# Two key-row copies and the mixer's normalisation change engines, and the gate projection moves ahead of the mixer output, in an eight-core hybrid layer

## What was changed

The copies of turned keys of heads 1 and 3 go from ScalarE to VectorE. The two halves of `norm(N, ...)` go from VectorE (subtract, multiply) to ScalarE (scale and bias), with a small VectorE operation that makes minus mean times rstd. `g` stands ahead of `o(0)`, `kt(0)` ahead of `low(down,0)`, and all four `kt` ahead of `hu(2,0)`. Further: `k(1,1)`, `blend(4,0)` and `w(0)` move in the start; `v(0,0)` stands ahead of `hu(1,0)` and so ahead of `r(3)`; three warm matmuls are added ahead of `A(5,1)`, two after `upb`, one is taken away ahead of `norm(F,0)`; `hd(2,5)` stands behind `back(1)`. Other steps only change the line of text.

```diff
 START (end)
-    hd(1,2) k(1,0) k(1,1) blend(4,0) mix(4,0) hd(1,3) hd(1,4) hd(1,5) w(0) mix(0,1) k(2,0) k(2,1) blend(0,1)
+    hd(1,2) k(1,0) mix(4,0) hd(1,3) hd(1,4) hd(1,5) k(1,1) blend(4,0) mix(0,1) blend(0,1) k(2,0) k(2,1) w(0)
...
-    A(0,0) hu(0,7) A(1,0) hu(1,0) r(3) A(0,1) hu(1,1) A(1,1) hu(1,2) v(0,0) A(2,0)
+    A(0,0) hu(0,7) A(1,0) v(0,0) hu(1,0) r(3) A(0,1) hu(1,1) A(1,1) hu(1,2) A(2,0)
 MIXER
-    A(4,1) A(5,0) warm(2) warm(2) hu(1,5) hu(1,6) A(5,1) hu(1,7) ga(0) ga(1) A(6,0)
+    A(4,1) A(5,0) warm(2) warm(3) warm(2) hu(1,5) hu(1,6) A(5,1) hu(1,7) ga(0) ga(1) A(6,0)
...
-    hu(2,0) low(down,0) hu(2,1) kt(0) kt(1) kt(2) kt(3) s(0) hu(2,2) s(1) hu(2,3)
-    s(2) hu(2,4) hu(2,5) o(0) o(1) norm(N,0) hu(2,6) hu(2,7) norm(N,1) low(down,1) g gates upb warm(6)
+    kt(0) low(down,0) kt(1) kt(2) kt(3) hu(2,0) hu(2,1) s(0) hu(2,2) s(1) hu(2,3)
+    s(2) hu(2,4) hu(2,5) g o(0) o(1) norm(N,0) low(down,1) gates hu(2,6) hu(2,7) norm(N,1) upb warm(8)
...
-    ao(1) tw(3) warm(13) norm(F,0) hd(2,1) hd(2,2) hd(2,3) hd(2,4) hd(2,5) zt(F,0) warm(4) back(1)
+    ao(1) tw(3) warm(12) norm(F,0) hd(2,1) hd(2,2) hd(2,3) hd(2,4) zt(F,0) warm(4) back(1) hd(2,5)
@@ scalar @@
+            def mixer_normed(hf):
+
+                act.wait_ge(*filled_count(("ga",)))
+                act.wait_ge(*filled_count(("o", hf)))
+                act.wait_ge(*after(shift_ready, hf + 1))
+                for t in (2 * hf, 2 * hf + 1):
+                    nc.scalar.activation(on[:, t, :], bank(("o", hf))[:, (t % 2) * D:(t % 2 + 1) * D], ACT.Identity,
+                                         scale=rstd[:, 0, t:t + 1], bias=shift_n[:, t:t + 1]).then_inc(*one(z_ready["N"]))
...
-                elif kind == "kt":
+                elif kind == "norm" and at[0] == "N":
+                    mixer_normed(at[1])
+                elif kind == "kt" and at[0] % 2 == 0:
                     k_rows(*at)
@@ vector @@
+            def k_rows(h):
+
+                dve.wait_ge(*filled_count(("kt", h)))
+                nc.vector.tensor_copy(kt[:, h, 0:NT - 1, :].rearrange("p c k -> p (c k)"),
+                                      bank(("kt", h))[:, 0:(NT - 1) * P]).then_inc(*one(kt_ready[1]))
...
+                elif kind == "kt" and at[0] % 2:
+                    k_rows(*at)
...
-                        dve.wait_ge(*filled_count(("ga",)))
-                        norm("N", hf, mixer_rows, on)
+                        dve.wait_ge(*after(rs_ready["N"], hf + 1))
+                        sl = slice(2 * hf, 2 * hf + 2)
+                        nc.vector.scalar_tensor_tensor(out=shift_n[:, sl], in0=mv[:, sl, 0], scalar=-1.0, in1=rstd[:, 0, sl],
+                                                       op0=ALU.mult, op1=ALU.mult).then_inc(*one(shift_ready))
```

More of the change, by code:

```diff
@@ L95 @@
     warm(18) norm(A,0) norm(A,1) zt(A,0) zt(A,1) warm(5) mix0(0) mix0(1) low(up,0) low(up,1) low(up,2) low(up,3)
-    low(up,4) low(up,5) xl(0) x5(1,0) x5(2,0) x5(1,1) x5(2,1) blend(1,0) mix(1,0) xl(1) blend(1,1) mix(1,1) warm(4)
-    fin(2) blend(2,0) mix(2,0) blend(2,1) mix(2,1) hd(0,0) hd(0,1) fin(3) blend(0,0) hd(0,2) hd(0,3) x5(0,0) wa
-    x5(3,0) x5(4,0) mix(0,0) hd(0,4) hd(0,5) hd(0,6) hd(0,7) k(0,0) k(0,1) mix(3,0) blend(3,0) hd(1,0) hd(1,1)
-    hd(1,2) k(1,0) k(1,1) blend(4,0) mix(4,0) hd(1,3) hd(1,4) hd(1,5) w(0) mix(0,1) k(2,0) k(2,1) blend(0,1)
@@ L100 @@
-    hd(1,6) hd(1,7) mix(3,1) x5(0,1) mix(4,1) blend(3,1) hu(0,0) w(1) x5(3,1) x5(4,1) blend(4,1) hu(0,1) hu(0,2)
-    w(2) k(3,0) k(3,1) w(3) tree r(0) r(1) hu(0,3) hu(0,4) r(2) hu(0,5) hu(0,6) A(0,0) hu(0,7) A(1,0) hu(1,0)
-    r(3) A(0,1) hu(1,1) A(1,1) hu(1,2)
+    low(up,4) low(up,5) xl(0) x5(1,0) x5(2,0) x5(1,1) x5(2,1) blend(1,0) mix(1,0) xl(1) blend(1,1) mix(1,1)
+    warm(4) fin(2) blend(2,0) mix(2,0) blend(2,1) mix(2,1) hd(0,0) hd(0,1) fin(3) blend(0,0) hd(0,2) hd(0,3)
+    x5(0,0) wa x5(3,0) x5(4,0) mix(0,0) hd(0,4) hd(0,5) hd(0,6) hd(0,7) k(0,0) k(0,1) mix(3,0) blend(3,0)
@@ L103 @@
+    hd(1,0) hd(1,1) hd(1,2) k(1,0) mix(4,0) hd(1,3) hd(1,4) hd(1,5) k(1,1) blend(4,0) mix(0,1) blend(0,1) k(2,0)
+    k(2,1) w(0) hd(1,6) hd(1,7) mix(3,1) x5(0,1) mix(4,1) blend(3,1) hu(0,0) w(1) x5(3,1) x5(4,1) blend(4,1)
+    hu(0,1) hu(0,2) w(2) k(3,0) k(3,1) w(3) tree r(0) r(1) hu(0,3) hu(0,4) r(2) hu(0,5) hu(0,6) A(0,0) hu(0,7)
+    A(1,0) v(0,0) hu(1,0) r(3) A(0,1) hu(1,1) A(1,1)
 """
 MIXER = """
-    v(0,0) A(2,0) hu(1,3) v(0,1) A(2,1) hu(1,4) v(1,0) A(3,0) A(3,1) warm(2) v(1,1) A(4,0) warm(2) A(4,1) A(5,0)
@@ L106 @@
-    warm(2) warm(2) hu(1,5) hu(1,6) A(5,1) hu(1,7) ga(0) ga(1) A(6,0) A(6,1) place A(6,2) warm(2) warm(2) A(6,3)
-    A(7,0) A(7,1) A(7,2) A(7,3) hu(2,0) low(down,0) hu(2,1) kt(0) kt(1) kt(2) kt(3) s(0) hu(2,2) s(1) hu(2,3)
-    s(2) hu(2,4) hu(2,5) o(0) o(1) norm(N,0) hu(2,6) hu(2,7) norm(N,1) low(down,1) g gates upb warm(6)
-    low(down,2) rows low(down,3) ogt(0) tw(0) low(down,4) hd(2,0) ogt(1) low(down,5) back(0) tw(1) tw(2) ao(0)
-    ao(1) tw(3) warm(13) norm(F,0) hd(2,1) hd(2,2) hd(2,3) hd(2,4) hd(2,5) zt(F,0) warm(4) back(1) table(gelu) biases
@@ L111 @@
-    hd(2,6) norm(F,1) hd(2,7) xbf clear_maxes selections
+    hu(1,2) A(2,0) hu(1,3) v(0,1) A(2,1) hu(1,4) v(1,0) A(3,0) A(3,1) warm(2) v(1,1) A(4,0) warm(2) A(4,1)
+    A(5,0) warm(2) warm(3) warm(2) hu(1,5) hu(1,6) A(5,1) hu(1,7) ga(0) ga(1) A(6,0) A(6,1) place A(6,2) warm(2)
+    warm(2) A(6,3) A(7,0) A(7,1) A(7,2) A(7,3) kt(0) low(down,0) kt(1) kt(2) kt(3) hu(2,0) hu(2,1) s(0) hu(2,2)
+    s(1) hu(2,3) s(2) hu(2,4) hu(2,5) g o(0) o(1) norm(N,0) low(down,1) gates hu(2,6) hu(2,7) norm(N,1) upb
@@ L112 @@
+    warm(8) low(down,2) rows low(down,3) ogt(0) tw(0) low(down,4) hd(2,0) ogt(1) low(down,5) back(0) tw(1) tw(2)
+    ao(0) ao(1) tw(3) warm(12) norm(F,0) hd(2,1) hd(2,2) hd(2,3) hd(2,4) zt(F,0) warm(4) back(1) hd(2,5)
+    table(gelu) biases hd(2,6) norm(F,1) hd(2,7) xbf clear_maxes
 """
 FFN = """
-    up(F,0,0) up(F,0,1) zt(F,1) fin(0) fin(1) up(F,0,2) up(F,0,3) up(F,1,0) clear_values up(F,1,1) up(F,1,2)
-    up(F,1,3) dn(F,0,0) dn(F,0,1) dn(F,0,2) dn(F,0,3) norm(B,0) dn(F,1,0) dn(F,1,1) z(0) dn(F,1,2) zt(B,0)
@@ L116 @@
-    dn(F,1,3) proj(0,0,0) norm(B,1) table(exp) proj(0,1,0) warm(8) rot(0,0,low) rot(0,1,low) zt(B,1) warm(5)
-    fold(0,0,low) fold(0,1,low) split(0,0,low) split(0,1,low)
+    selections up(F,0,0) up(F,0,1) zt(F,1) fin(0) fin(1) up(F,0,2) up(F,0,3) up(F,1,0) clear_values up(F,1,1)
+    up(F,1,2) up(F,1,3) dn(F,0,0) dn(F,0,1) dn(F,0,2) dn(F,0,3) norm(B,0) dn(F,1,0) dn(F,1,1) z(0) dn(F,1,2)
+    zt(B,0) dn(F,1,3) proj(0,0,0) norm(B,1) table(exp) proj(0,1,0) warm(8) rot(0,0,low) rot(0,1,low) zt(B,1)
@@ L118 @@
+    warm(5) fold(0,0,low) fold(0,1,low) split(0,0,low)
 """
 ATTENTION = """
[L120 to L128, removed]
@@ L129 @@
-    S(3,b,1) E(2,b,1) S(3,c) V(2,a) E(2,c) turn(3) V(2,b) mlpw(4) divide(1) V(2,c) E(3,a,0) E(3,a,1) sums(2)
-    divide(2) mlpw(5) E(3,b,0) E(3,b,1) V(3,a) wo(0,0) E(3,c) V(3,b) V(3,c) wo(1,0) wo(0,1) table(gelu) sums(3)
-    divide(3)
+    split(0,1,low) proj(0,0,1) proj(0,1,1) z(1) rot(0,0,high) rot(0,1,high) fold(0,0,high) fold(0,1,high)
+    split(0,0,high) split(0,1,high) vb(0) sel(0,0,0) proj(1,0,0) proj(1,1,0) sel(0,1,0) rot(1,0,low)
+    rot(1,1,low) sel(0,0,1) sel(0,1,1) S(0,c) fold(1,0,low) split(1,0,low) sel(1,0,0) fold(1,1,low)
@@ new lines @@
+    split(1,1,low) S(0,a,0) S(0,a,1) sel(1,1,0) sel(1,0,1) xbo S(0,b,0) S(0,b,1) sel(1,1,1) vb(1) turn(0)
+    S(1,a,0) warm(4) E(0,a,0) S(1,a,1) proj(1,0,1) E(0,a,1) proj(1,1,1) rot(1,0,high) rot(1,1,high)
+    fold(1,0,high) E(0,b,0) fold(1,1,high) split(1,0,high) S(1,b,0) E(0,b,1) split(1,1,high) S(1,b,1) V(0,a)
+    S(1,c) E(0,c) sel(2,0,0) sel(2,1,0) sel(2,0,1) sel(2,1,1) turn(1) V(0,b) S(2,a,0) V(0,c) mlpw(0) E(1,a,0)
+    S(2,a,1) E(1,a,1) E(1,b,0) sums(0) mlpw(1) S(2,b,0) E(1,b,1) V(1,a) S(2,b,1) S(2,c) E(1,c) sel(3,0,0)
@@ L132 @@
+    sel(3,1,0) sel(3,0,1) turn(2) sel(3,1,1) V(1,b) divide(0) V(1,c) S(3,a,0) mlpw(2) E(2,a,0) E(2,a,1) sums(1)
+    mlpw(3) S(3,a,1) E(2,b,0) S(3,b,0) S(3,b,1) E(2,b,1) S(3,c) V(2,a) E(2,c) turn(3) V(2,b) mlpw(4) divide(1)
+    V(2,c) E(3,a,0) E(3,a,1) sums(2) divide(2) mlpw(5) E(3,b,0) E(3,b,1) V(3,a) wo(0,0) E(3,c) V(3,b) V(3,c)
+    wo(1,0) wo(0,1) table(gelu) sums(3)
 """
 MLP = """
-    wo(0,2) wo(1,1) wo(1,2) mlpw(6) norm(M,0) warm(9) zt(M,0) norm(M,1) warm(11) up(M,0,0) up(M,0,1) zt(M,1)
@@ L135 @@
[L135 to L138, removed]
+    divide(3) wo(0,2) wo(1,1) wo(1,2) mlpw(6) norm(M,0) warm(9) zt(M,0) norm(M,1) warm(11) up(M,0,0) up(M,0,1)
+    zt(M,1) up(M,0,2) up(M,0,3) mlpw(7) xbm(0) up(M,1,0) up(M,1,1) xbm(1) up(M,1,2) up(M,1,3) dn(M,0,0)
@@ L139 @@
+    dn(M,0,1) dn(M,0,2) dn(M,0,3) norm(G,0) dn(M,1,0) dn(M,1,1) dn(M,1,2) zt(G,0) dn(M,1,3) xbg up(G,0,0)
+    norm(G,1) up(G,0,1) up(G,0,2) zt(G,1) up(G,0,3) dn(G,0,0) up(G,1,0) up(G,1,1) up(G,1,2) up(G,1,3) dn(G,0,1)
+    dn(G,0,2) dn(G,0,3) dn(G,1,0) dn(G,1,1) dn(G,1,2) dn(G,1,3)
 """
@@ L300, in hybrid_kernel @@
         rstd = sb("rstd", [P, 2, NT])
```

(10 more changed lines are left out.)

## The program it belongs to

```python
def layer(x):                                   # per core: x is (512, 256)
    x = x + mixer(layernorm(x))                 # RWKV-like, 4 heads, the part that the change touches
    x = x + butterfly_ffn(layernorm(x))
    x = x + attention_block(layernorm(x))       # 16 heads, then an MLP
    return x + butterfly_ffn(layernorm(x))

def mixer(z):
    r, w, k, v, g = ...                         # five blends of z and its shifted copy, projected
    for t in tokens:                            # h: one 128x64 state per head
        o[t] = r[t] @ (h + bonus * outer(k[t], v[t]))
        h = h * exp(-exp(w[t])) + outer(k[t], v[t])
    mu, var = o.mean(-1), o.var(-1)             # over 256 features
    o = (o - mu) * rsqrt(var + EPS) * gn_w + gn_b
    return (o * (g * sigmoid(g))) @ o_W.T
```

## Baseline

| what | before |
|---|---|
| time, median of 3 | 253.07 us (251.65 to 254.59) |
| profiled execution | time 252.2 us, span of the slowest core 250.4 us |
| spans of the 8 cores | 247.2 to 250.4 us |
| busy: PE, VectorE, ScalarE, GpSimd | 91%, 75%, 49%, 30% |

### Its profile

How to read it: one execution, slowest core, us unless ns; L and a number is a source line. 1 busy time by engine, 2 the same in 40 slices (tenths; PEclk the granted TensorE clock), 3 DMA queues, 4 the chain that set the end, 5 groups by cost and what they waited for, 6 DMA issues and landing times.

```text
span 250.4 us, 6238 instructions; the slowest of 8 cores (247.2 to 250.4 us)
## 1 busy us (share of the span) xinstructions
PE 228.6 (91%) x2557; PEld 168.4 (67%) x2567; DVE 186.6 (75%) x392; ACT 123.2 (49%) x267; POOL 74.7 (30%) x80
## 2 busy tenths in 40 slices
PE   8589999975969699999999999999999899999994
PEld 3235444663558466899958766665546599999994
DVE  0845999998967999995569989889828477359621
ACT  2107799712295936752043846677573275015400
POOL 4268343000000111830114565505592520032000
PEclk9999999999799999999999999999999999999999
DMA  5999600000040018500000000000000000000011
GB/s 159 305 323 335 238 6 1 5 5 3 3 168 8 1 27 270 208 0 3 0 1 3 3 0 3 0 3 0 3 3 0 1 3 0 3 0 0 4 42 42
DMA packets 3388, 13.64 MB, mean 54 GB/s; under 512 B 384, under 2 KB 800, under 8 KB 2720
## 3 DMA queue, kind: packets, MB, share of 16 engines
q1 hardware_dynamic: 3360, 13.25, 15.9%
HBM read 12.72 MB, written 0.52 MB: 53 GB/s over the span
## 4 chain that ended last, share of the span: by engine, by line
PE 59%; DVE 26%; issue 5%; ACT 4%; POOL 3%; DMA 2%; SPq 0%; DVEq 0%; ACTq 0%; POOLq 0%
PE ring L1601 14%; PE ring L1584 12%; PE attn_out L1803 4%; PE ring L1569 3%; DVE stats L1037 3%; PE ring L1754 3%; PE ring L1723 3%; PE ring L1778 3%; PE ring L1708 2%; PE attn_out L1870 2%; DMA cols_ident_twiddles<-in_tables 2%; DVE v_ones L1301 2%; PE ring L1641 2%; PE ring L1736 2%; PE ring L1513 2%
## 5 line engine op out<-in xcount | busy, mean ns | idle before, releaser
L662 POOL TENSOR_TENSOR rstd<-rstd,minus_half 128x2 f32<-128x2 f32 (+1 forms) x12 | 9.4, 781 | 100.0 <-DVE rstd L1043 80.9
L1870 PE MATMUL attn_out<-zeros 128*128 128x512 bf16 x89 | 24.3, 412 | 2.5 <-DVE zeros L1028 1.2
L1241 DVE TENSOR_REDUCE maxes<-ring 128x2 f32<-128x512 f32 (+4 forms) x35 | 24.5, 758 | 1.8 <-PE ring L1736 1.8
L1358 DVE TENSOR_TENSOR hidden_low<-decay_blocks,hidden_high 128x512 fp32r<-128x512 f32 x24 | 19.4, 807 | 0.8
L880 ACT ACTIVATE decay_blocks<-ring,up_bias 128x256 f32<-128x256 f32 x32 | 13.4, 471 | 13.1 <-PE ring L1584 13.1
L1601 PE MATMUL ring<-w_down,hidden_high 128*128 128x256 f32 x64 | 18.2, 284 | 0.0
L1601 PE MATMUL ring<-w_down_low,hidden_high 128*128 128x256 f32 x64 | 18.1, 283 | 0.0
L1601 PE MATMUL ring<-w_down,hidden_low 128*128 128x256 f32 x64 | 18.1, 283 | 0.0
L1584 PE MATMUL ring<-z_t_low,w_up 128*128 128x256 f32 x64 | 17.9, 280 | 0.0
L1870 PEld LDWEIGHTS attn_out<-zeros 128*128 128x128 bf16 x99 | 9.5, 103 | 12.3 <-issue 3.5
L1356 DVE CAST hidden_high<-decay_blocks 128x512 fp32r<-128x512 f32 x24 | 10.8, 450 | 6.1 <-ACT decay_blocks L880 6.1
(11 more groups left out here) (220 smaller groups left out, 667.9 us busy)
## 6 DMA issues: line engine op xcount, KB each, us to landing
w_mlp<-in_wm SPq DMA_DIRECT2D x2, 1024.0 KB, 9.0
w_mlp<-in_w_exp_t SPq DMA_DIRECT2D x1, 1028.0 KB, 12.2
v_ones<-in_w_con SPq DMA_DIRECT2D x1, 1024.0 KB, 14.9
w_attention<-in_w_attn SPq DMA_DIRECT2D x1, 1024.0 KB, 5.6
w_mlp<-in_low_up SPq DMA_DIRECT2D x1, 1016.0 KB, 10.1
w_attention<-in_low_down SPq DMA_DIRECT2D x1, 1016.0 KB, 20.4
x_in<-in_x SPq DMA_DIRECT2D x1, 512.0 KB, 4.5
w_k<-in_wk SPq DMA_DIRECT2D x1, 512.0 KB, 16.3
```

The lines of the kernel that those rows point to most:

```text
L1241: nc.vector.tensor_reduce(maxes[:, t % 2, qt, MAX_ROW[gs[0]]:MAX_ROW[gs[-1]] + 1:step], src, AX_X, ALU.max).then_inc(*one(maxs))
L1358: nc.vector.tensor_tensor(low, src, high.bitcast(F32), ALU.subtract).then_inc(*one(hidden_low))
L1870: mm(obank[0], zeros[:, 0:P], zeros[:, :], start=True, stop=True)
```

## Timing with the edit

The edit saved 0.51% of the run time.

| | before | changed |
|---|---|---|
| time, median of 20 runs each | 253.57 us (251.65 to 255.09) | 252.32 us (250.91 to 253.63) |
| ratio to before, 95% interval | | 0.9949 (0.9932 to 0.9966) |
| span of the slowest core, profiled execution | 250.4 us | 249.8 us |
| spans of the 8 cores, profiled execution | 247.2 to 250.4 us | 246.9 to 249.8 us |

A forecast was written before the change was run, and what follows sets the result against it. Bounds by stage: TensorE and VectorE alternating until about 67 us, then ScalarE's copies, VectorE from 76 us, TensorE from the FFN near 98 us. 253.1 - 1.1 + 0.7 = 252.7 us, stated as 252.6, range 250.6 to 254.4.

The forecast's parts named there:

- The copies of the turned keys: Before the chunk states: last of the four copies ready some 1.5 us sooner, states starting only about 0.7 us earlier.
- the 1.1 us up to the first gating product: Keys and normalisation together: first gating product near 86.05 instead of 87.16 us, 1.1 us earlier.
- the gate's matmuls: On TensorE ahead of the mixer's output: they take most of the states' 0.7 us from the second half's statistics.
- moving the normalisation from VectorE to ScalarE: VectorE sheds two pairs of 0.99 us, gains two tiny operations: nominally 1.7 us, not all kept.
- ScalarE's chain: ScalarE must do gate, both normalisations and affine in a row, 1.07 us per pair, so not all 1.7 us is kept.
- The three added warm matmuls: Ahead of A(5,1): about 1.2 us added on the path, perhaps 0.5 us back in ga, net cost 0.7 us.
- v(0,0) ahead of r(3): In the reordered start, before the scores' levels: taken as neutral in the sum.
- its way to a loss: Added warm matmuls give nothing back and v(0,0) ahead of r(3) delays the levels another 1 us: 254.2 us.
- hd(2,5), one step of the FFN's weight preparation: Behind back(1): first FFN matmul 0.4 us forward, but TensorE then waits for the second half's normalisation: 0.
- the moved k(1,1), blend(4,0) and w(0): The reordered start of the kernel, taken as neutral.

## Afterwards

### Why the prediction was right in its total, and where it was wrong

The prediction was 252.6 us; 252.32 was measured, and the change is faster by 0.51%. Its direction was right. The closeness of the total is in part luck: the prediction started from 253.1 us, the median of three runs, and forecast a gain of 0.5 us; the twenty runs have 253.57 us before and a gain of 1.25 us. Some of its terms missed and made up for each other.

**The main cause.** The copies of the turned keys, two of four moved to VectorE and none left behind other ScalarE work. This part alone, added to the kernel before, took 251.75 us (ratio 0.9956), as good as the whole change (0.9949). The prediction had the mechanism (ScalarE's four copies hold up the chunk states, and the VectorE multiply-adds moved behind them give a part back) and put the states 0.7 us earlier. They came 0.9 us earlier, 8.6 instead of 9.5 us behind the tanh of the gate's first projection, while the last key copy ended 1.9 us earlier.

**The step that failed: what the 1.1 us up to the first gating product is made of.** The prediction held that the gate's matmuls, placed ahead of the mixer's output, take most of the keys' gain from the second half's statistics, and that moving the normalisation from VectorE to ScalarE carries the rest, of nominally 1.7 us. The sum came out: from the tanh of the gate's first projection to the first gating product it takes 19.2 instead of 20.3 us. But the gate's matmuls took 0.06 us, and the keys kept their 0.9 us. With normalisation and gate put back as they were, the kernel took 251.88 us, ratio 0.9953, the same as with them changed, and the stage is 0.1 us longer. VectorE sheds two pairs of 0.99 us, but ScalarE's pair takes 1.02 us and each half must wait for the small VectorE operation that makes its bias (0.71 us before the second), so that ScalarE's chain (normalise, two products, normalise, affine) now ends last and VectorE waits 1.02 us for it. I had named this chain and priced it too low. The Trainium skill's page "ScalarE: Activation LUTs", under "What ACT_TABLE_LOAD costs", gives an activation with immediate scale and bias 186 ns and 0.833 ns per column, 93 ns more for each per-partition operand, and an overlap of 93 ns back to back; the estimate for this pair by it is 1.08 us, and the trace has 1.02.

**What it didn't see: the clock.** Before the change TensorE waited 1.1 to 1.6 us for the first key copy, and behind this wait the granted clock fell from 2.4 to 1.2 GHz on two of eight cores; their 48 state matmuls took up to 3.24 us, against 2.32 on the cores that kept the clock. With the copies split the wait is 0.66 us, and no core of eight lost the clock there. In the changed order this matters more: with the keys alone put back it fell on seven of eight cores and the kernel took 255.39 us, and with six warm matmuls in the wait, the keys still as late, 253.77 us. The Trainium skill, page "TensorE: Matmul & The Clock Gate", Part 1, says that the clock has these two levels, that activity releases the lower one, and that the moment varies from run to run of one kernel; the traces agree, since the fall doesn't follow the length of the wait: in the kernel before two cores lost the clock behind 1.41 us and four kept it behind 1.6 us, and with the keys put back the wait was 1.6 us on all eight and one kept it. The four that kept it had had the lower clock some 11 us earlier. Why it was seven there was not tried. The prediction read the slowest core alone, whose clock was 1.00 at the states.

**The three added warm matmuls: a size that isn't settled.** Predicted: 1.2 us on the path, 0.5 back, 0.7 net. The traces bear out the cost where the clock is low (1.2 us) and show less back: 0.3 us, the gate's first projection taking 1.68 instead of 1.98. Where the clock is high they cost 0.6 us and give nothing back. Without them the kernel took 250.85 us, ratio 0.9891 against 0.9949; that is 1.5 us, but from five runs, and the two intervals together allow anything from 0.6 to 2.4. That they are a loss is shown, that they are twice the term isn't.

**v(0,0) ahead of r(3), taken as neutral.** This moves one projection of the values on TensorE to a place ahead of a projection of `r`, further from the level of the scores, A(2,0), that it stood just ahead of. As its way to a loss the prediction gave it 1 us, and the traces bear that out rather than the 0 of its sum: TensorE's stall in that level grew from 0.92 to 2.06 us (medians of the cores), and behind it the clock was low on 20 of 40 cores with this order and on none of 24 without. With that step alone put back the kernel took 251.43 us, ratio 0.9924 (0.9894 to 0.9954), and the stretch from the decay tree (VectorE's products of decays ahead of the scores) to the gate's tanh was 25.2 instead of 26.5 us; by the ratios it is 0.6 us better, but the intervals overlap. The stalls end 2.1 to 2.9 us after a 16 KB load of instructions has started. In the changed order this load starts 8.2 instead of 7.45 us behind the tree, while the stall begins at 8.6 instead of 8.8: TensorE, it seems, comes to the end of its loaded instructions no later and gets the next ones later. That is a reading of the traces, not a test.

**hd(2,5), one step of the FFN's weight preparation, moved behind the mixer's last addition, predicted 0.** From the first gating product on, the FFN's first matmul did come 0.4 us sooner, and the second half's `z_t_low`, the low part of its normalised rows, 0.2 us later relative to the first half's: 0.2 us kept. The step wasn't tried alone; one warm matmul fewer stands in the same stretch, but VectorE, which makes what that matmul waits for, has one multiply-add less there.

**What stays open.** The stretch behind that, whose steps keep their order, is 0.6 us shorter (142.9 instead of 143.5 us) in the changed kernel and in all five kernels derived from it, and not in the one derived from the kernel before. The FFN's back-to-back matmuls take 282 instead of 284 ns each on average. What does this was not tried; neither were the moved k(1,1), blend(4,0) and w(0), nor the two warm matmuls added behind the gates. The total isn't closed either. In the one profiled execution of each the changed kernel is 2.0 us later at the gate's tanh, counted from the tree, and wins 1.95 us behind it, which leaves nothing of the 1.25 us that twenty runs of the slowest core show. The parts aren't independent: by the ratios the keys are worth 0.44% (1.1 us) alone and 1.3% (3.4 us) in the changed order.

### What to carry to other kernels

A copy that TensorE waits for costs twice: the wait, and the clock behind it if the wait is long enough. Split such copies between engines, and look at all eight cores, since a fall of the clock that the slowest core doesn't show may decide the next version. Ask which copy the wait is for: here it was the first, so the work ahead of it counted as much as the copies themselves. Work moved off a busy engine pays only until the other engine's chain ends last; count that chain with its waits, not its busy time. Warm matmuls put ahead of work that is ready are plain delay, and cost most where the clock is low.

### What the runs showed of the hardware

- A wait of TensorE of about 1.6 us doesn't settle the clock. With 1.59 or 1.60 us four cores of the kernel before kept 2.4 GHz while two with 1.41 us fell to 1.2 GHz; with the old key copies in the changed order seven of eight cores fell behind 1.6 us. Six matmuls on zeros within it (1.24 us for the five of them that the trace has) kept the clock at 2.4 GHz on all eight.
- TensorE stalls at a fixed place of its instructions, with nothing released that the profile shows, for 0.9 to 1.5 us in the kernel before and 1.9 to 2.3 us when 1 us of other matmuls was moved from just before it to further ahead. Every core shows it; the stall begins at nearly the same time behind the tree and ends later. Each of the 172 such stalls over 0.8 us in the eight profiled kernels (45 to 70 us) ends 2.1 to 2.9 us after the start of a 16 KB load of instructions.
- The FFN's back-to-back 128x256 matmuls ran with 284 ns each on all eight cores of two of the eight kernels and with 282 ns on all cores of the other six, with the same steps in that stretch.
